# Multiplying a dense adjacency matrix in pairs of tiles, and moving the normalisation off GpSimd

## Chip, cores and metric

The kernel runs on one core of a Trainium2 chip. The metric is the device time of one execution in microseconds, from launch to end; the profile's span runs from the first to the last instruction of a profiled execution and is a little shorter.

## What is computed

A graph layer with a residual connection and a layer normalisation. `adj` is 8192 x 8192 in fp32 (268 MB), `x` is 8192 x 64.

```python
h = x @ W                       # 8192 x 64
y = x + (adj @ h + b)
m = mean(y, axis=-1); v = var(y, axis=-1)
out = (y - m) / sqrt(v + 1e-5)
```

## The kernel before

**Tiles.** The rows of `adj` are worked in 64 tiles of 128 rows, 4.19 MB each; four tiles make a block of 512 rows, 16 blocks. TensorE contracts over partitions, so `adj` must stand with its columns on the partitions. The kernel gets there in two steps. GpSimd loads each tile with four indirect DMAs (`load`, L377), each 128 partitions x 2048 elements (1 MB): partition quarter `a` holds the column quarter `a` of 32 rows. VectorE then turns each such part in place by 32 x 32 squares (L294, `STREAM_TRANSPOSE`), after which a slice of 32 elements from each of the four parts (`chunk`) has 128 columns of `adj` on the partitions and 128 rows as its elements. The tiles live in a `ring` of five slots in SBUF.

**Multiplying.** For each tile TensorE runs 64 chunks (L189): the stationary operand is `h[:, chunk, :]`, 128 x 64, the moving one the turned chunk, 128 x 128. Even and odd chunks go to the two column halves of the array and to two halves of the PSUM bank `acc[n % 2]`. The trace counts two matmul instructions and two weight loads for each such product. `add_x` (L198) adds `x` into the same sums. ScalarE takes the finished tile out of PSUM with the bias (L158) into `sum_t`. When a block of four tiles is there, `to_rows` (L206) turns it back to rows and adds the two halves, by products with the constant `fold`, in the middle of the next block's first tile.

**Normalising.** VectorE reads the rows (`row_stats`, `row_moments`, L258 to L269): statistics, a copy `y`, and moments. GpSimd then makes the reciprocal deviation by a power of -0.5 (L338 to L342), subtracts the mean and multiplies (`centre`, `scale`, L245 and L251) and SyncE stores the block. On GpSimd's queue this work, `normalise(b)`, stands behind the loads of tile 4b + 11. `row_stats(b)` on VectorE waits until the block before it is `centred`.

**Order around the ring.** GpSimd issues the loads of tile n when tile n - 5 is multiplied (L370). TensorE starts on tile n when its four parts are turned. The queues of the engines are in order.

**The start.** SyncE loads `x` into the fifth ring slot, GpSimd fills constants (L323 to L336) and index lists (L356, L362), and only then issues the first load. TensorE transposes `x` and multiplies it by `W` to get `h`, with ScalarE copying; the fifth slot can be loaded when that is done.

**The end.** The last two tiles (62 and 63, `LATE = 2`) are loaded in four lots of 512 columns each, four DMAs a lot with rows of 2 KB (L385), so that turning and multiplying can start on a lot. The last block is normalised tile by tile (`tile_stats`, `tile_scale`, L271 to L291), with the power on GpSimd (L393 to L399), between the turns on VectorE.

Of the kernel before, what the change touches and what calls it, by code (L numbers as in the profile page):

```python
# [5 lines left out]
def gnn_residual_layernorm(nc: bass.Bass, x: bass.AP, adj: bass.AP, w: bass.AP, bias: bass.AP, out: bass.AP):  # L6
# [8 lines left out]

    fp32 = mybir.dt.float32
    uint32 = mybir.dt.uint32
    ALU = mybir.AluOpType
    ACT = mybir.ActivationFunctionType

    P = 128
# [10 lines left out]
    WIDTH = 512  # L32
    LOTS = QUAD // WIDTH
    CPL = WIDTH // SQ
# [7 lines left out]
    LATE = 2  # L42
    END = TILES - LATE
    assert XP == 2 * SQ and CHUNKS == XP and SPT * QUAD >= XP * F and LOTS == SPT

    ctx = ExitStack()
    with ctx:
# [14 lines left out]
        piece = sb("piece", [P, LATE * LOTS * SPT], uint32)  # L62
# [6 lines left out]
        y = sb("y", [P, TPB, F])  # L69
        centred = sb("centred", [P, TPB, F])  # L70
        normed = sb("normed", [P, 2, TPB, F])
        stats = sb("stats", [P, TPB, 6])
        moments = sb("moments", [P, TPB, 2])
        var_eps = sb("var_eps", [P, TPB])
        rstd = sb("rstd", [P, TPB])
        eps = sb("eps", [P, TPB])
        minus_half = sb("minus_half", [P, TPB])

# [3 lines left out]
        h_ps = [pb(f"h_ps{g}", [P, GROUP * 2 * F]) for g in range(2)]  # L82

# [6 lines left out]
        lot_landed = [[sem(f"lot_landed{i}_{k}") for k in range(LOTS)] for i in range(LATE)]  # L90
# [11 lines left out]
        y_ready = sem("y_ready")  # L102
# [3 lines left out]
        centred_ready = sem("centred_ready")  # L106
        normed_ready = sem("normed_ready")
        last_stored = sem("last_stored")
# [3 lines left out]
        adj_pieces = adj.rearrange("n (a w) -> (n a) w", a=NQ * LOTS)  # L112
        out_v = out.rearrange("(b p t) k -> b p t k", b=BLOCKS, t=TPB)
        out_tile = out.rearrange("(b t p) k -> b t p k", b=BLOCKS, t=TPB)[LAST]
        def lots(n):

            return ring[:, n % RING, :, :].rearrange("p s w -> p (s w)").rearrange(
                "p (k s w) -> p k s w", k=LOTS, s=SPT)

# [3 lines left out]
        def _(sp):  # L123
# [4 lines left out]
            for t in range(TPB):  # L128
                sp.wait_ge(normed_ready, LAST + t + 1)
                sp.dma_start(out_tile[t], normed[:, LAST % 2, t, :]).then_inc(last_stored, 16)  # L130
# [5 lines left out]
        def _(act):  # L136
# [16 lines left out]
            for n in range(TILES):  # L153
                b, t = divmod(n, TPB)
                act.wait_ge(tile_done, n + 1)
                if t == 0 and b >= 2:
                    act.wait_ge(rows_ready, b - 1)
# [4 lines left out]
        def _(pe):  # L162
# [38 lines left out]
            def to_rows(b):  # L201
                pe.wait_ge(sum_left, (b + 1) * TPB)
                if b >= 2:
                    pe.wait_ge(y_ready, b - 1)
# [220 lines left out]
```

## Time and profile before

| | us |
|---|---|
| median of 3 runs | 689.2 (689.07 to 689.25) |
| profiled execution, device time | 688.43 |
| its span | 686.6 |
| TensorE busy (share) | 556.2 (81%) |
| VectorE busy (share) | 606.8 (88%) |
| GpSimd busy (share) | 308.2 (45%) |
| ScalarE busy (share) | 35.6 (5%) |

PE is TensorE, PEld its weight loads, DVE is VectorE, ACT ScalarE, POOL GpSimd, SP SyncE. Busy time does not say what bounds a stage; for that the rows below show who waits for whom, and how busy the 16 DMA engines are in a stretch. "PEclk" is the granted share of TensorE's full clock. Records of the DMA that issues a load (`DMA_INDIRECT`) show GpSimd's time to issue, not the transfer.

### The profile page before, as it was taken

Reading aid. Unit: us, or ns where it says so; the run is one execution under the profiler, and the core shown is the slowest. Engines: PE = TensorE matmul, PEld = TensorE weight load, DVE = VectorE, ACT = ScalarE, POOL = GpSimd, SP = SyncE. Lnnn points to the kernel's source line nnn. Section 1 sums busy time; section 2 is a strip of 40 time slices with the busy share of each in tenths; the row PEclk is TensorE's granted clock in tenths of the full one; section 3 lists DMA queues with packets and bytes.
Section 4 is the critical chain, followed back from the end, with each engine's and each line's share of the span. In section 5 each row is a group of like instructions: output and inputs, shape, how many; then the busy total and the mean of one; then the engine's idle time right before and its main releaser. Section 6 shows DMA issues by size and latency. Waiting matters only on the chain.

```text
span 686.6 us, 18630 instructions
## 1 busy us (share of the span) xinstructions
PE 556.2 (81%) x8768; PEld 538.3 (78%) x8768; DVE 606.8 (88%) x412; ACT 35.6 (5%) x105; POOL 308.2 (45%) x373
## 2 busy tenths in 40 slices
PE   4987888788797878879788778879879797876974
PEld 4886888788797877879778778869779787776963
DVE  2899998989899898989999899999999899999584
ACT  3300000000000000000000000000000000000000
POOL 7644344344525335443434534343452532547731
PEclk9999999999999999999999999999999999999998
DMA  8999999999999999999999999999999999999930
GB/s 316 424 420 421 421 418 422 419 419 422 419 419 422 420 421 421 418 420 420 420 421 420 421 420 421 421 421 421 419 419 420 421 420 419 421 421 413 364 147 6
DMA packets 41468, 273.86 MB, mean 399 GB/s; under 512 B 5552, under 2 KB 7472, under 8 KB 9520
## 3 DMA queue, kind: packets, MB, share of 16 engines
q0 software_dynamic: 38272, 268.45, 94.4%
q1 hardware_dynamic: 2880, 4.20, 1.7%
q8 instruction: 68, 1.11, 0.7%
q10 hardware_dynamic: 240, 0.03, 0.0%
q14 instruction: 8, 0.07, 0.0%
HBM read 270.57 MB, written 2.10 MB: 397 GB/s over the span
## 4 chain that ended last, share of the span: by engine, by line
DMA 57%; PE 14%; POOL 12%; DVE 10%; issue 5%; DVEq 1%; POOLq 0%; ACT 0%
DMA ring<-in_adj_dram,quarter 57%; PE acc L189 13%; DVE ring L294 9%; POOL ring L377 7%; POOL ring L385 4%; PE rows_ps L206 1%; DVEq L266 1%; DVE stats L262 0%; DVE moments L268 0%; PE acc L198 0%; POOL quarter L356 0%; POOL piece L362 0%; DVE y L263 0%; POOL rstd L342 0%; POOL centred L245 0%
## 5 line engine op out<-in xcount | busy, mean ns | idle before, releaser
L294 DVE STREAM_TRANSPOSE ring<-ring 128x2048 f32<-128x2048 f32 (+1 forms) x257 | 586.2, 2294 | 59.9 <-DMA ring<-in_adj_dram,quarter 58.6
L189 PE MATMUL acc<-ring,h 128*64 128x128 f32 x8192 | 508.7, 285 | 110.7 <-DVE ring L294 108.9
L189 PEld LDWEIGHTS acc<-ring,h 128*64 128x64 f32 x8192 | 485.0, 144 | 124.3 <-issue 101.8
L377 POOL DMA_INDIRECT ring<-in_adj_dram,quarter x248 | 234.0, 943 | 334.1 <-PE acc L189 275.4
L158 ACT ACTIVATE sum_t<-acc,bias_col 128x128 f32<-128x128 f32 x64 | 23.5, 367 | 625.7 <-PE acc L189 625.7
L385 POOL DMA_INDIRECT ring<-in_adj_dram,piece x32 | 30.3, 946 | 12.7 <-issue 9.4
L206 PE MATMUL rows_ps<-fold,sum_t 128*128 128x64 f32 x120 | 31.2, 403 | 0.0
L206 PEld LDWEIGHTS rows_ps<-fold,sum_t 128*128 128x128 f32 x120 | 29.1, 327 | 2.6 <-issue 2.6
L198 PE MATMUL acc<-x_t,ident 128*64 128x64 f32 x256 | 22.5, 233 | 0.0
L198 PEld LDWEIGHTS acc<-x_t,ident 128*64 128x64 f32 x256 | 20.7, 147 | 0.0
L170 PE MATMUL acc<-ident,ring 128*64 128x128 f32 x128 | 9.6, 313 | 8.8 <-DMA ring<-in_x_dram 8.8
L262 DVE BATCH_NORM_STATS2 stats<-rows_ps 128x6 f32<-128x64 f32 x60 | 8.8, 205 | 8.7 <-POOL centred L245 8.7
L342 POOL TENSOR_TENSOR rstd<-var_eps,minus_half 128x4 f32<-128x4 f32 x15 | 15.7, 1046 | 1.2
L170 PEld LDWEIGHTS acc<-ident,ring 128*64 128x64 f32 x128 | 8.6, 161 | 9.5 <-issue 8.8
L251 POOL TENSOR_TENSOR normed<-centred,rstd 128x256 f32<-128x256 f32 x15 | 9.2, 613 | 1.9
L245 POOL TENSOR_TENSOR centred<-y,moments 128x256 f32<-128x256 f32 x15 | 9.1, 606 | 0.0
L395 POOL TENSOR_TENSOR var_eps<-moments,eps 128x1 f32<-128x1 f32 x4 | 0.8, 189 | 17.5 <-DVE moments L280 17.5
L180 PE MATMUL h_ps<-w,x_t 128*128 128x128 f32 x64 | 7.5, 278 | 1.0 <-ACT x_t L144 1.0
L180 PEld LDWEIGHTS h_ps<-w,x_t 128*128 128x128 f32 x64 | 7.4, 191 | 1.2 <-issue 1.2
L268 DVE BATCH_NORM_AGGREGATE moments<-stats 128x2 f32<-128x6 f32 x60 | 5.7, 157 | 1.4
L144 ACT COPY x_t<-acc 128x128 f32<-128x128 f32 x32 | 6.2, 280 | 8.8 <-PE acc L170 8.4
L263 DVE COPY y<-rows_ps 128x256 f32<-128x256 f32 x15 | 6.0, 400 | 0.0
(26 smaller groups left out, 23.2 us busy)
## 6 DMA issues: line engine op xcount, KB each, us to landing
ring<-in_adj_dram,quarter POOLq DMA_INDIRECT x248, 33.7
ring<-in_x_dram SPq DMA_DIRECT2D x1, 2048.0 KB, 7.9
out_dram<-normed SPq DMA_DIRECT2D x15, 128.0 KB, 7.1
ring<-in_adj_dram,piece POOLq DMA_INDIRECT x32, 16.5
out_dram<-normed SPq DMA_DIRECT2D x4, 32.0 KB, 1.8
w<-in_L_gnn_W_dram ACTq DMA_DIRECT2D x2, 16.0 KB, 7.4
bias_col<-in_L_gnn_b_dram ACTq DMA_DIRECT2D x1, 0.2 KB, 6.9
```

What stands on the lines that cost most here:

```text
L158: nc.scalar.activation(sum_t[:, b % 2, t * P:(t + 1) * P], acc[n % 2][:, 0:P], ACT.Identity, bias=bias_col[:, 0:1]).then_inc(sum_left, 1)
L170: last = nc.tensor.matmul(xt_ps[g % 2][e * F:(e + 1) * F, n * P:(n + 1) * P], x_sb[:, e * SQ + g * GROUP + n, :], ident[:, :], start=True, ...
L180: last = nc.tensor.matmul(h_ps[g % 2][:, n * 2 * F:(n + 1) * 2 * F], x_t[:, g * GROUP + n, :, :].rearrange("k a r -> k (a r)"), w2[:, :, : ...
L189: return nc.tensor.matmul(acc[n % 2][e * F:(e + 1) * F, 0:P], h[:, chunk, :], rows, start=(chunk < 2), stop=(chunk >= CHUNKS - 2))
L198: nc.tensor.matmul(at, ident[:, e * F:(e + 1) * F], x_t[:, v:v + VPT, a, :], start=False, stop=False)
L206: last = nc.tensor.matmul(rows_ps[b % 2][:, t, :], sum_t[:, b % 2, :].rearrange("m (p t) -> m t p", t=TPB)[:, t, :], fold[:, :], start=Tru ...
L245: eng.tensor_tensor(centred[:, :, :], y[:, :, :], moments[:, :, 0:1].to_broadcast([P, TPB, F]), ALU.subtract).then_inc(centred_ready, 1)
L251: eng.tensor_tensor(normed[:, b % 2, :, :], centred[:, :, :], rstd[:, :].rearrange("p (t a) -> p t a", a=1).to_broadcast([P, TPB, F]), ALU ...
L294: return nc.vector.transpose(at, at)
L342: pool.tensor_tensor(rstd[:, :], var_eps[:, :], minus_half[:, :], ALU.pow).then_inc(rstd_ready, 1)
L377: pool.indirect_dma_start(ring[:, n % RING, s, :], None, adj_quarters, bass.IndirectOffsetOnAxis(ap=quarter[:, j:j + 1], axis=0),).then_in ...
L385: pool.indirect_dma_start(lots(n)[:, k, s, :], None, adj_pieces, bass.IndirectOffsetOnAxis(ap=piece[:, j:j + 1], axis=0),).then_inc(lot_la ...
```

## The change

- Tiles 0 to 55 are multiplied in 28 pairs: one matmul per chunk covers two ring slots, 256 columns, into one bank of `acc`. Where the two tiles are in slots 4 and 0 (`spills`, every fifth pair), two matmuls of 128 columns are made instead, the second into the bank `spill`. A pair is done, taken out by ScalarE and given back to the ring as a whole (`tile_done` rises by two, `done_with`). `to_rows` stands after a quarter of a pair's chunks.
- Tiles 56 to 63 are multiplied singly.
- The block's normalisation: VectorE makes statistics straight from PSUM, without the copy `y`, and later `shift` = -mean x deviation (`row_shift`); ScalarE makes the output as scale x rows + shift, four activations from PSUM (`normalise`); GpSimd keeps the addition of eps and the power (`block_rstd`). `to_rows` of a block waits for ScalarE's reads of the same PSUM bank two blocks earlier.
- The last block: four PSUM places `late_ps`, no copy. Tiles 0 and 1 of it get their power from GpSimd behind all loads, tiles 2 and 3 on VectorE: a first guess from the bits and three Newton steps (`tile_rstd`), then one operation for the result (`tile_apply`).
- Tile 62 is loaded in two lots of 1024 columns, tile 63 in lots of 512, 512, 512, 256 and 256. VectorE turns 1024 elements at a time there and waits for each DMA by itself.
- At the start GpSimd fills the index list first, issues two loads, and then fills the constants; the lists for the lots follow after tile 4's loads.

The core of the diff:

```diff
+    LOTS = {TILES - 2: (1024, 1024), TILES - 1: (512, 512, 512, 256, 256)}
+    END = TILES - len(LOTS)
+    PAIRS = (TILES - 2 * TPB) // 2
+    PAIRED = 2 * PAIRS
+        def spills(i):
+            return 2 * i % RING == RING - 1
+        def done_with(n):
+            return n // 2 * 2 + 2 if n < PAIRED else n + 1
...
+            def normalise(b):                              # ScalarE
+                act.wait_ge(shift_ready, b + 1)
+                for t in range(TPB):
+                    last = nc.scalar.activation(normed[:, b % 2, t, :], rows_ps[b % 2][:, t, :], ACT.Identity,
+                                                bias=shift[:, b % 2, t:t + 1], scale=rstd[:, b % 2, t:t + 1])
...
+            def multiply_pair(i, chunk):                   # TensorE
+                if second > first:
+                    rows = ring[:, first:second + 1, :, at].rearrange("p i s w -> p (i s) w")
+                    return nc.tensor.matmul(acc[i % 2][e * F:(e + 1) * F, 0:2 * P], h[:, chunk, :], rows, ...)
+                nc.tensor.matmul(acc[i % 2][e * F:(e + 1) * F, 0:P], h[:, chunk, :], ring[:, first, :, at], ...)
+                return nc.tensor.matmul(spill[e * F:(e + 1) * F, 0:P], h[:, chunk, :], ring[:, second, :, at], ...)
...
             def row_stats(b):                              # VectorE
-                nc.vector.tensor_copy(y[:, :, :], rows_ps[b % 2][:, :, :]).then_inc(y_ready, 1)
+            def row_shift(b):
+                dve.wait_ge(rstd_ready, b + 1)
+                nc.vector.scalar_tensor_tensor(shift[:, i, :], moments[:, :, 0], -1.0, rstd[:, i, :],
+                                               ALU.mult, ALU.mult).then_inc(shift_ready, 1)
+            def tile_rstd(t):
+                nc.vector.tensor_scalar(late_var[:, t:t + 1], late_moments[:, t, 1:2], EPS, None, ALU.add)
+                nc.vector.tensor_scalar(half_var[:, :], late_moments[:, t, 1:2], EPS, 0.5, ALU.add, ALU.mult)
+                nc.vector.tensor_scalar(halved[:, :], late_var[:, t:t + 1].bitcast(int32), 1, None,
+                                        ALU.logical_shift_right)
+                nc.vector.tensor_scalar(root[0][:, :].bitcast(int32), halved[:, :], -1, MAGIC, ALU.mult, ALU.add)
+                for i in range(STEPS):                     # 3, each step waits for the one before
+                    nc.vector.tensor_scalar(slope[:, :], root[i][:, :], root[i][:, 0:1], half_var[:, 0:1], ...)
+                    nc.vector.tensor_scalar(to, slope[:, :], 1.5, root[i][:, 0:1], ALU.subtract, ALU.mult)
...
+                if b < BLOCKS - 2:                         # VectorE, behind the turns of tile n = 4 b + t
+                    if t == 2 and b >= 2:
+                        row_shift(b - 2)
+                    if t == 2 and b > 0:
+                        row_stats(b - 1)
+                elif b == BLOCKS - 2:
+                    if t == 1:
+                        row_shift(b - 2)
+                        row_stats(b - 1)
+                elif t == 0:
+                    row_shift(b - 2)
+                elif t == 1:
                     row_stats(b - 1)
+            for n in LOTS:
+                for k, at, width, lot in lots(n):
+                    subs = TURN // width
+                    for s in range(0, SPT, subs):
+                        for landed in lot_landed[n, k][s:s + subs]:
+                            dve.wait_ge(landed, 16)
+                        turn(lot[:, s:s + subs, :].rearrange("p s (c r) -> p s c r", r=SQ)).then_inc(lot_turned, 1)
+                    if (n, k) == (END, 0):
+                        tile_moments(0)
+                    elif (n, k) == (END, 1):
+                        row_shift(LAST - 1)
+                        tile_apply(0)
+                    elif (n, k) == (END + 1, 0):
+                        tile_moments(1)
+                    elif (n, k) == (END + 1, 1):
+                        tile_apply(1)
+                    elif (n, k) == (END + 1, 3):
+                        tile_moments(2)
+            tile_rstd(2)
+            tile_apply(2)
+            tile_moments(3)
+            tile_rstd(3)
+            tile_apply(3)
...
+            load_part(0, 0)                                # GpSimd
+            load_part(0, 1)
             pool.memset(w2[:, :, :], 0.0).then_inc(rest_zeroed, 1)
...
+            for n in range(END):
+                    pool.wait_ge(tile_done, done_with(n - RING))
+                if n >= 11 and (n - 11) % TPB == 0:
+                    block_rstd((n - 11) // TPB)
+            for n in LOTS:
+                pool.wait_ge(tile_done, done_with(n - RING))
+                if n == END:
+                    block_rstd(LAST - 2)
+                for k, at, width, place in lots(n):
+                    for s in range(SPT):
+                        pool.indirect_dma_start(place[:, s, :], ...).then_inc(lot_landed[n, k][s], 16)
+            block_rstd(LAST - 1)
+            for t in range(POOLED):                        # tiles 0 and 1 of the last block
...
```

## Rows read from the trace of the kernel before

**Rows 1.** The page: span, and busy time of each engine.

```profile
span 686.6 us, 18630 instructions
...
PE 556.2 (81%) x8768; PEld 538.3 (78%) x8768; DVE 606.8 (88%) x412; ACT 35.6 (5%) x105; POOL 308.2 (45%) x373
```

**Rows 2.** Stretch in the middle; columns: PE, PEld, DVE, ACT, POOL, PEclk, DMA share, GB/s.

```profile
200.00:240.00 40.00, 33.48 (x542) 32.39 (x540) 37.15 (x26) 1.47 (x4) 18.22 (x22) 0.96 1.01 420
```

**Rows 3.** Timeline of VectorE: start, length, line; in brackets the idle time before it.

```profile
30.95 2.31 DVE L294 STREAM_TRANSPOSE ring<-ring 128x2048 f32<-128x2048 f32 x1 [0.17 <-DMA ring<-in_adj_dram,quarter]
...
602.08 2.31 DVE L294 STREAM_TRANSPOSE ring<-ring 128x2048 f32<-128x2048 f32 x1 [0.16 <-DMA ring<-in_adj_dram,quarter]
...
642.88 2.31 DVE L294 STREAM_TRANSPOSE ring<-ring 128x2048 f32<-128x2048 f32 x1 [0.52 <-DMA ring<-in_adj_dram,quarter]
```

**Rows 4.** DMA queues on the page: packets, MB, share of 16 engines.

```profile
q8 instruction: 68, 1.11, 0.7%
```

**Rows 5.** Stretches at the end of the load, all engines.

```profile
646.00:650.00 4.00, 4.00 (x68) 3.76 (x66) 0.00 (x0) 0.00 (x0) 3.09 (x4) 1.00 0.90 327
650.00:654.00 4.00, 3.35 (x60) 3.11 (x56) 0.14 (x1) 0.37 (x1) 3.46 (x6) 1.00 0.83 304
654.00:658.00 4.00, 0.39 (x4) 0.42 (x6) 3.91 (x11) 0.00 (x0) 2.97 (x5) 0.93 0.57 223
658.00:662.00 4.00, 4.00 (x44) 3.76 (x42) 3.87 (x6) 0.00 (x0) 0.74 (x2) 0.64 0.56 216
662.00:664.00 2.00, 2.00 (x41) 2.00 (x39) 2.00 (x3) 0.00 (x0) 0.00 (x0) 1.00 0.31 102
```

**Rows 6.** Timeline: GpSimd's last load issue and VectorE's wait for it.

```profile
650.92 0.95 POOL L385 DMA_INDIRECT ring<-in_adj_dram,piece  x1 [0.30 <-issue]
...
653.86 0.62 DVE L262 BATCH_NORM_STATS2 stats<-rows_ps 128x6 f32<-128x64 f32 x4 [8.67 <-POOL centred L245]
```

**Rows 7.** Timeline: from the last turn to the last arithmetic.

```profile
672.54 2.36 DVE L294 STREAM_TRANSPOSE ring<-ring 128x1024 f32<-128x1024 f32 x2
...
676.30 0.37 ACT L158 ACTIVATE sum_t<-acc,bias_col 128x128 f32<-128x128 f32 x1 [8.68 <-PE acc L189]
...
677.20 0.23 DVE L277 BATCH_NORM_STATS2 stats<-rows_ps 128x6 f32<-128x64 f32 x1 [0.54 <-PE rows_ps L214]
...
677.64 0.18 DVE L280 BATCH_NORM_AGGREGATE moments<-stats 128x2 f32<-128x6 f32 x1
677.86 0.28 DVE L282 TENSOR_SCALAR centred<-y,moments 128x64 f32<-128x64 f32 x1
...
678.82 0.25 DVE L290 TENSOR_SCALAR normed<-centred,rstd 128x64 f32<-128x64 f32 x1 [0.68 <-POOL rstd L398]
```

**Rows 8.** Start: first load, first product, and the stretch of 6 to 14 us.

```profile
6.10 1.20 POOL L377 DMA_INDIRECT ring<-in_adj_dram,quarter  x1 [0.30 <-POOL piece L362]
...
27.52 0.44 PE L189 MATMUL acc<-ring,h 128*64 128x128 f32 x4 [0.68 <-ACT h L150]
...
6.00:14.00 8.00, 5.21 (x60) 5.02 (x62) 1.97 (x1) 2.16 (x12) 6.07 (x7) 1.00 0.90 329
```

**Rows 9.** Timeline of tiles: rows of a block, one tile, GpSimd's answer, a burst at low clock.

```profile
598.25 2.08 PE L206 MATMUL rows_ps<-fold,sum_t 128*128 128x64 f32 x8
...
604.90 6.97 PE L189 MATMUL acc<-ring,h 128*64 128x128 f32 x124
...
612.14 0.95 POOL L385 DMA_INDIRECT ring<-in_adj_dram,piece  x1 [3.24 <-PE acc L189]
...
657.62 0.70 PE L189 MATMUL acc<-ring,h 128*64 128x128 f32 x4 [4.26 <-DVE ring L294]
...
658.28 3.19 PE L189 MATMUL acc<-ring,h 128*64 128x128 f32 x30
```

**Rows 10.** VectorE: four moments in a row; turns of 1024 elements, by form.

```profile
605.32 0.38 DVE L268 BATCH_NORM_AGGREGATE moments<-stats 128x2 f32<-128x6 f32 x4
...
L294 DVE STREAM_TRANSPOSE ring<-ring 128x1024 f32<-128x1024 f32 x2 | 2.4, 1212 | 0.0
```

More of the change, by code:

```diff
@@ L41, in gnn_residual_layernorm @@
     LAST = BLOCKS - 1
-    LATE = 2
-    END = TILES - LATE
-    assert XP == 2 * SQ and CHUNKS == XP and SPT * QUAD >= XP * F and LOTS == SPT
+    LOTS = {TILES - 2: (1024, 1024), TILES - 1: (512, 512, 512, 256, 256)}
+    END = TILES - len(LOTS)
+    PAIRS = (TILES - 2 * TPB) // 2
+    PAIRED = 2 * PAIRS
+    TURN = 1024
+    POOLED = 2
+    STEPS = 3
+    MAGIC = 0x5F3759DF - (1 << 31)
+    assert XP == 2 * SQ and CHUNKS == XP and SPT * QUAD >= XP * F
+    assert all(sum(widths) == QUAD for widths in LOTS.values())
     ctx = ExitStack()
@@ L61, in gnn_residual_layernorm @@
         quarter = sb("quarter", [P, TILES * SPT], uint32)
-        piece = sb("piece", [P, LATE * LOTS * SPT], uint32)
+        piece = sb("piece", [P, sum(len(widths) for widths in LOTS.values()), SPT], uint32)
         x_t = sb("x_t", [P, SQ, NQ, SQ])
@@ new lines, in _ @@
+                    for chunk in range(CHUNKS):
+                        last = multiply(n, chunk, ring[:, n % RING, :, chunk * SQ:(chunk + 1) * SQ])
+                        if chunk == 1:
+                            add_x(n, acc[n % 2])
+                        elif chunk == CHUNKS // 2 and t == 0 and b > 0:
+                            to_rows(b - 1)
+                        elif chunk == CHUNKS // 4 and b == LAST and t > 0:
+                            tile_to_rows(t - 1)
+                else:
+                    for k, at, width, lot in lots(n):
+                        pe.wait_ge(lot_turned, lot_turns[n, k])
+                        for c in range(width // SQ):
+                            last = multiply(n, at // SQ + c, lot[:, :, c * SQ:(c + 1) * SQ])
+                            if k == 0 and c == 1:
+                                add_x(n, acc[n % 2])
+                            elif k == 0 and c == 8:
+                                tile_to_rows(t - 1)
@@ L390, in _ @@
-                if n >= 11 and (n - 11) % TPB == 0:
-                    normalise((n - 11) // TPB)
-            normalise(LAST - 1)
-            for t in range(TPB):
-                pool.wait_ge(moments_ready, LAST + t + 1)
-                pool.tensor_tensor(var_eps[:, t:t + 1], moments[:, t, 1:2], eps[:, t:t + 1],
+                            place[:, s, :], None, adj.rearrange("n (a w) -> (n a) w", w=width),
+                            bass.IndirectOffsetOnAxis(ap=piece[:, lot, s:s + 1], axis=0),
+                        ).then_inc(lot_landed[n, k][s], 16)
```

294 lines of the change are left out of this document (162 added, 132 removed).

## The prediction

> **What bounds the kernel now.** I read the page first: of a span of 686.6 us TensorE is busy 556.2 and VectorE 606.8 [rows 1], so both look close to the limit. The stretches in the middle show otherwise: there the DMA engines are busy 1.01 of the time at 420 GB/s [rows 2], and VectorE, with 37.15 of 40 us, still waits before nearly every turn for the part it is to turn. So the bulk is set by the load of `adj`: 4.19 MB a tile. The pace is read from VectorE's rows, for there the last part of a tile is turned as soon as it has landed: tile 1 at 30.95, tile 57 at 602.08, tile 61 at 642.88 [rows 3]. That is 611.93 us for 60 tiles, 10.20 us each, where 420 GB/s would give 9.99. The missing 0.2 us a tile shows at the end of the stream. From 646 to 664 the share falls through 0.90 and 0.83 to 0.57, 0.56 and 0.31 [rows 5]: some engines have run out while others still carry parts of every tile. The idle share adds up to 4 x (0.10 + 0.17 + 0.43 + 0.44) + 2 x 0.69 = 5.9 us of all 16 engines, or 11.9 us each if it is eight that finish early. A tile is complete when its slowest engine is done, so those that lag set the pace.
>
> What delays them I read from the queues: instructions are themselves fetched by DMA, 68 packets and 0.7% of 16 engines [rows 4], 0.007 x 16 x 686.6 = 77 us of one engine's time. Spread over eight engines that is 9.6 us each, near the 11.9 above. That it is these eight is my inference; no row names an engine.
>
> Then the end. The last `adj` bytes move shortly after 664, for which I take 664.4 [rows 5], the last arithmetic ends at 678.82 + 0.25 = 679.07 [rows 7], and 7.5 us of store and end follow. Ahead of it VectorE stood 8.67 us, until 653.86, for `centred`, which GpSimd wrote only after the last of 32 load issues at 650.92 [rows 6]. The turns of the last two tiles therefore ran behind their data: the last ended at 672.54 + 2.36 = 674.90, ten us after it.
>
> **The change, part by part.** Sums are made against the profiled execution, 688.43 us (span 686.6 and 1.83 around it); the median of the runs shown is 689.2, 0.77 above it, and the gain is taken off that.
>
> Start. The first two loads are now issued after four constant fills and four index fills, by my count at about 2.3 instead of 6.10 us [rows 8]; the remaining fills (1.7 us) follow, and loads go on at about 6.7 against 8.85. But `x` occupies the DMA until about 8, so most of this lead only competes with it. What can be won is what was not moved between 6 and 14 us: 8 x (1 - 329/420) = 1.7 us [rows 8], if all gaps close; 0.5 if part of it is the small packets of that stretch. I take 1.1. The weights are loaded some 4 us later and `x` about one; the first product started at 27.52 [rows 8] and must now wait for tile 1 anyway, turned at 30.95 + 2.31 = 33.26 in the old kernel [rows 3], so that neither is on the path.
>
> Pairs. A tile's 124 matmul instructions take 6.97 us, 56 ns each [rows 9]; at twice the columns I take twice that, so a pair of `adj` products lasts 2 x 7.3 = 14.6 us, plus 2.1 for `to_rows` in every other pair, plus about 2.0 for a low clock at its start (below): 16.6 to 18.7 us in a period of 20.4. TensorE was not the bound, so this is worth nothing by itself. Pairs give both ring slots back together, and later. When tile 2i+1 has landed, three tiles are still queued, 30.6 us of work. The pair starts 2.5 us later (one turn) and ends at 21.2 at the latest; GpSimd issues 0.27 us after (604.90 + 6.97 against 612.14) [rows 9]. That leaves nine us of queued transfers on the lagging engines. On those that run up to 12 us ahead the queue will sometimes be empty; they wait for the others in any case.
>
> Instructions. Of 128 `adj` matmul instructions a tile, 22 pairs that lie in neighbouring slots keep 128 a pair, 6 pairs that wrap round the ring keep 256, 8 single tiles 128 each: 5,376 instead of 8,192, and as many weight loads less. 5,632 of 18,630 instructions [rows 1] go, 30% of the fetches: 0.30 x 77 = 23 us of engine time, 2.9 us on each of eight engines. Bounds: nothing, if the lag has another cause, and 4 if all 11.9 us and a little more are fetches. I take 2.9.
>
> Normalising. VectorE loses the copy into `y` and gains a tiny `shift`; ScalarE gains four scaled copies a block, at most 4 x 0.37 us by its 128x128 form [rows 7], against a period of 41, in front of no eviction that TensorE needs soon. GpSimd keeps two small operations a block. No queue here is near its limit, so zero. One new order: on VectorE, behind tile 57's turns stand `row_shift(12)` and `row_stats(13)`, which need a GpSimd step behind tile 59's loads and TensorE's rows of block 13. By the pair times above they come about 2.5 us late; VectorE has 10.2 - 9.3 = 0.9 us a tile to recover it.
>
> Last tiles. In two tiles of 2 KB rows the stream took (664.4 - 642.88) / 2 = 10.8 us a tile against 10.2. Tile 62 goes to 4 KB rows (I take 10.4), tile 63 partly to 1 KB, for which there is no row: 10.8 to 12, taken 11.2. Together zero, within 0.8. GpSimd starts on tile 62 when tile 57 is multiplied. The singles begin behind the last pair, so I put that 12.5 us after tile 57's turn; it was 611.87 - 604.39 = 7.5. Of the 5 us, 28 issues of 1.25 us (the pitch of 31 from 612.14 to 650.92) instead of 32 make good all, `block_rstd(13)` in front costs 1.3 again, and the issues end about when tile 62 has landed. `block_rstd(14)` then takes 1.3 more. VectorE leaves tile 61 about 3.6 us behind its landing (one turn, `row_stats`, some lateness), needs eight turns of 1.21 us [rows 10] and a `tile_moments`, 10.3 us, for tile 62, which lands in 10.4, and so reaches the `row_shift(14)` that needs GpSimd 3.5 us behind the landing, two us after it is served. So the 8.67 us stall goes, and what is late next is VectorE itself: from 3.5 + 0.5 (`shift`, `tile_apply`) eight turns of 9.7 us, two `tile_moments` at 0.6 and a `tile_apply` bring its last turn to 15.2 us after tile 62, 4.0 after tile 63.
>
> Behind it. The last turn, eight chunks on TensorE, eviction and row product took 677.20 - 674.90 = 2.3 us [rows 7] and are as long as before. `tile_rstd` on VectorE replaces the trip to GpSimd: from the end of the moments (677.82) to the product at 678.82 it was 1.0 us. Nine steps that each wait for the last, at 0.22 us (677.64 to 677.86), are 2.0; at a quarter more, 2.5; back to back, 0.1 each (four in 0.38 [rows 10]), 0.9. I take 2.0. It runs for tile 2 beside TensorE's last chunks, for tile 3 on the path. From the last turn to the end are 2.3 + 0.6 + 2.0 + 0.25 = 5.2 us against 4.2. So the arithmetic ends 4.0 + 5.2 = 9.2 us after the last load, against 679.07 - 664.4 = 14.7: 5.5 gained. Bounds: 9.4 if VectorE keeps up with the landings (last turn 1.2 after tile 63) and the steps take 0.1; 1.5 if GpSimd keeps it waiting four us after all.
>
> The Trainium skill speaks of such small steps: its page "VectorE: DVE Perf Modes", section "The TRN2 errata", gives 58 cycles at 0.96 GHz plus the elements for a step in SBUF, an estimate of 0.06 us. By it the nine would take 0.6 us and the end come 1.4 earlier, at 678.3; the row of 0.18 us for two values per lane [rows 7] speaks against it, so I keep the row.
>
> Sum: 1.1 + 2.9 + 0 + 5.5 = 9.5 us. 689.2 - 9.5 = **679.7 us**.
>
> **The rivals.** (a) The end is given back: GpSimd's last issue slips, and VectorE stands at `row_shift(14)` as it now stands at `row_stats`. For it: the issue order is still loads first. Against it: four issues fewer and two us of slack. With four us of stand and half of the instruction term it gives 1.1 + 1.5 + 1.5 - 0.8 = 3.3 gained, about 685.9. (b) The fetches are not the cause of the lag: 689.2 - 6.6 = 682.6, inside the range. (c) Slower: TensorE stays at the low clock. Behind a gap of 4.26 us its 30 instructions took 3.19 us, 106 ns each [rows 9], with the granted clock at 0.64 on the mean of that stretch, so mostly at the lower of its two levels, 1.2 of 2.4 GHz [rows 5]; in the middle the mean was 0.96 [rows 2]. Pairs lengthen the gaps from about 2.5 to 4 us and more, so many pairs may begin so. One such start costs 0.70 + 3.19 - 34 x 0.056 = 2.0 us, and the nine above cover it. If a whole pair ran so, it would last 28 us, with `to_rows` 32; the lagging engines' queue runs dry once a pair takes over 30.6 - 2.5 - 0.3 = 27.8. Every other pair would then lose 4 us, 14 times: 56 us, near 736. It decides only if the clock stays down through nearly all of a pair, and no stretch of the trace shows that.
>
> The rule that speaks for (c) is in the skill's page "TensorE: Matmul & The Clock Gate", section "HAM oscillation": bursts between waits for loads start each time at the half clock. The trace agrees for one gap, 4.26 us, and the burst behind it was at the full clock again after 662, 0.64 and then 1.00 [rows 5].
>
> **How the numbers follow.** Forecast with (b) in it 0.84, (a) 0.08, (c) 0.05, other mishaps 0.03. Best ends: 1.7 + 4 + 0.8 + 9.4 = 15.9 gained, 673.3; worst 0.5 + 0 - 0.8 + 1.5 = 1.2, at 688.0. All four at once are unlikely either way: the range is 674.0 to 686.5, which takes in (a) and (b). About 0.2%, 1.4 us, is what a measurement can tell from no change. Faster 0.88, the same 0.05, slower 0.07.
>
> **What the profile would show.** Right: the pace of last parts near 10.15 us a tile; about 13,000 instructions and 47 instruction packets; a shorter stretch of half-busy DMA; middle slices at 420 GB/s as before; no wait of VectorE for GpSimd over two us in the end; last arithmetic some 9 us behind the last load. Wrong: gaps in the DMA share between pairs, a granted clock of 0.5 through whole pairs, a `tile_rstd` of 4 us, or a stand of VectorE before tile 63.

## The result, and the profile after

The changed kernel takes **670.77 us** (median, 670.51 to 670.90) against 689.13 before: a ratio of 0.9733, 95% interval 0.9716 to 0.9750. The forecast was 679.7 with a range of 674.0 to 686.5. The direction was right; the gain, 18.4 us, is nearly twice the 9.5 forecast, and the time lies below the range.

The page of the kernel after: the span and the busy times that answer to [rows 1], and the instruction queue that answers to [rows 4].

```profile
span 668.9 us, 13015 instructions
...
PE 547.1 (82%) x5952; PEld 438.6 (66%) x5952; DVE 607.5 (91%) x431; ACT 47.2 (7%) x143; POOL 288.2 (43%) x355
...
q8 instruction: 46, 0.75, 0.5%
```

The middle of the kernel after, the stretch of [rows 2] (columns: PE, PEld, DVE, ACT, POOL, PEclk, DMA share, GB/s):

```profile
200.00:240.00 40.00, 33.13 (x280) 23.91 (x279) 37.57 (x26) 2.14 (x6) 16.37 (x18) 0.91 1.01 421
```

The middle is as it was: the DMA engines full at 421 GB/s, TensorE and VectorE with time to spare, and the granted clock a little lower than the 0.96 of before. Nothing was gained or lost there that a bandwidth figure would show. The pace of last parts, read from VectorE's timeline as in [rows 3], does show it: tile 1's last part, tile 61's, and then the last turn of all and the last arithmetic.

```profile
29.62 2.31 DVE L404 STREAM_TRANSPOSE ring<-ring 128x2048 f32<-128x2048 f32 x1 [0.15 <-DMA ring<-in_adj_dram,quarter]
...
637.21 2.31 DVE L404 STREAM_TRANSPOSE ring<-ring 128x2048 f32<-128x2048 f32 x1 [0.22 <-DMA ring<-in_adj_dram,quarter]
...
659.01 1.25 DVE L404 STREAM_TRANSPOSE ring<-ring 128x1024 f32<-128x1024 f32 x1
...
663.86 0.23 DVE L368 BATCH_NORM_STATS2 late_stats<-late_ps 128x6 f32<-128x64 f32 x1 [1.07 <-PE late_ps L297]
...
666.64 0.34 DVE L400 TENSOR_SCALAR late_normed<-late_ps,late_moments,late_rstd 128x64 f32<-128x64 f32 x1
```

Tile 1 is turned at 29.62 instead of 30.95, and 60 tiles take 607.59 us, 10.127 each instead of 10.199. The last arithmetic ends at 666.64 + 0.34 = 666.98. The stretches in which the load runs out, after and (two finer cuts than [rows 5]) before:

```profile
648.00:652.00 4.00, 4.00 (x72) 3.76 (x69) 4.00 (x6) 1.39 (x5) 0.00 (x0) 1.00 1.01 368
652.00:656.00 4.00, 4.00 (x80) 4.00 (x78) 3.97 (x7) 0.37 (x1) 0.74 (x2) 1.00 0.58 219
656.00:657.00 1.00, 1.00 (x16) 0.76 (x14) 1.00 (x2) 0.00 (x0) 0.00 (x0) 1.00 0.59 190
657.00:658.00 1.00, 1.00 (x24) 1.00 (x22) 1.00 (x2) 0.00 (x0) 0.00 (x0) 1.00 0.34 121
658.00:658.50 0.50, 0.50 (x14) 0.50 (x10) 0.50 (x1) 0.00 (x0) 0.00 (x0) 1.00 0.12 33
658.50:659.00 0.50, 0.50 (x14) 0.50 (x12) 0.47 (x3) 0.00 (x0) 0.00 (x0) 1.00 0.00 0
```

```profile
664.00:664.50 0.50, 0.50 (x14) 0.50 (x12) 0.50 (x1) 0.00 (x0) 0.00 (x0) 1.00 0.06 20
664.50:665.00 0.50, 0.50 (x14) 0.50 (x11) 0.50 (x2) 0.00 (x0) 0.00 (x0) 1.00 0.00 0
```

The last bytes of `adj` move until about 658.4 after and 664.4 before. The half-empty stretch is shorter: 4 x 0.42 + 0.41 + 0.66 + 0.5 x 0.88 = 3.2 us of idle DMA time where the prediction counted 5.9.

And one view that the prediction never opened, the closing instructions of each engine. Before, then after (first the duration in ns three times, as smallest, median and largest of one, then the start in us):

```profile
L47 PEldq DRAIN  x1: 485/485/485, 676.7 to 676.7; - x1
L47 POOLq DRAIN  x1: 8183/8183/8183, 678.1 to 678.1; - x1
L47 DVEq DRAIN  x1: 263/263/263, 678.9 to 678.9; - x1
L47 SPq COMPARE_BRANCH  x1: 33/33/33, 680.6 to 680.6; - x1
```

```profile
L54 POOLq DRAIN  x1: 9271/9271/9271, 653.0 to 653.0; - x1
L54 SPq COMPARE_BRANCH  x1: 33/33/33, 668.5 to 668.5; - x1
```

GpSimd closes with a drain that takes 8 to 9 us. Before, GpSimd computed the last tile's `rstd`, so the drain began at 678.1 and ran to 686.3, and the span ended at 686.6, although SyncE had seen the last store land by 680.6. After, GpSimd's last operation is tile 61's `rstd`; its drain runs from 653.0 to 662.3 behind other work, and the span ends 0.4 us after SyncE is through, 1.9 us after the last arithmetic. Before, the time from the last arithmetic to the end of the span was 7.5 us.

So the 17.7 us between the two profiled executions (688.43 and 670.71) divide like this:

| stretch | before | after | gained | forecast |
|---|---|---|---|---|
| to tile 1's last part | 30.95 | 29.62 | 1.3 | 1.1 |
| 60 tiles, to tile 61's last part | 611.93 | 607.59 | 4.3 | 2.9 |
| last two tiles, to the last bytes of `adj` | 21.5 | 21.2 | 0.3 | 0 |
| last bytes to last arithmetic | 14.7 | 8.6 | 6.1 | 5.5 |
| last arithmetic to the end of the span | 7.5 | 1.9 | 5.6 | 0 |

The medians lie 0.6 further apart than the profiled executions.

### The profile page after: what moved, and what is told of

Same layout as the page of the kernel before. It is cut to its first block, busy times and chain, and to the rows that moved or that the text cites. A ratio compares the mean times of both kernels' runs of the same rounds, so it can differ in the third digit from the quotient of the medians.

```text
span 668.9 us, 13015 instructions
## 1 busy us (share of the span) xinstructions
PE 547.1 (82%) x5952; PEld 438.6 (66%) x5952; DVE 607.5 (91%) x431; ACT 47.2 (7%) x143; POOL 288.2 (43%) x355
## 4 chain that ended last, share of the span: by engine, by line
PE 43%; DMA 37%; POOL 9%; DVE 7%; issue 4%; ACT 0%; POOLq 0%; DVEq 0%
DMA ring<-in_adj_dram,quarter 37%; PE acc L263 25%; POOL ring L458 8%; DVE ring L404 7%; PE acc L265 5%; PE h_ps L267 5%; PE rows_ps L290 4%; PE acc L272 3%; PE acc L281 1%; POOL quarter L452 0%; POOL rstd L484 0%; DVE slope L388 0%; PE late_ps L297 0%; PE h_ps L281 0%; PE h_ps L297 0%
## 5 line engine op out<-in xcount | busy, mean ns | idle before, releaser
L263 PE MATMUL acc<-ring,h 128*64 128x256 f32 x2816 | 342.7, 399 | 83.0 <-DVE ring L404 82.3
L263 PEld LDWEIGHTS acc<-ring,h 128*64 128x64 f32 x2816 | 231.3, 145 | 176.4 <-issue 92.0
L265 PE MATMUL acc<-ring,h 128*64 128x128 f32 x768 | 87.7, 282 | 18.4 <-DVE ring L404 18.4
L267 PE MATMUL h_ps<-ring,h 128*64 128x128 f32 x768 | 86.8, 279 | 0.0
L265 PEld LDWEIGHTS acc<-ring,h 128*64 128x64 f32 x768 | 59.5, 140 | 21.2 <-issue 16.0
L272 PE MATMUL acc<-ring,h 128*64 128x128 f32 x1024 | 61.2, 278 | 4.8 <-DVE ring L404 4.8
L272 PEld LDWEIGHTS acc<-ring,h 128*64 128x64 f32 x1024 | 58.5, 140 | 6.0 <-issue 4.3
L267 PEld LDWEIGHTS h_ps<-ring,h 128*64 128x64 f32 x768 | 60.7, 142 | 0.0
L214 ACT ACTIVATE sum_t<-acc,bias_col 128x256 f32<-128x256 f32 x22 | 10.4, 474 | 426.3 <-PE acc L263 377.6
L520 POOL DMA_INDIRECT ring<-in_adj_dram,piece x28 | 26.5, 948 | 8.4 <-issue 8.4
L199 ACT ACTIVATE normed<-rows_ps,shift,rstd 128x64 f32<-128x64 f32 x60 | 19.3, 409 | 1.8 <-DVE shift L363 1.8
L281 PE MATMUL acc<-x_t,ident 128*64 128x64 f32 x232 | 17.7, 264 | 0.0
L211 ACT ACTIVATE sum_t<-acc,bias_col 128x128 f32<-128x128 f32 x6 | 2.2, 367 | 110.5 <-PE h_ps L267 110.5
```

The source lines that it names most:

```text
L199: last = nc.scalar.activation(normed[:, b % 2, t, :], rows_ps[b % 2][:, t, :], ACT.Identity, bias=shift[:, b % 2, t:t + 1], scale=rstd[:, ...
L263: return nc.tensor.matmul(acc[i % 2][e * F:(e + 1) * F, 0:2 * P], h[:, chunk, :], rows, start=start, stop=stop)
L265: nc.tensor.matmul(acc[i % 2][e * F:(e + 1) * F, 0:P], h[:, chunk, :], ring[:, first, :, at], start=start, stop=stop)
L267: return nc.tensor.matmul(spill[e * F:(e + 1) * F, 0:P], h[:, chunk, :], ring[:, second, :, at], start=start, stop=stop)
L272: return nc.tensor.matmul(acc[n % 2][e * F:(e + 1) * F, 0:P], h[:, chunk, :], rows, start=(chunk < 2), stop=(chunk >= CHUNKS - 2))
L281: nc.tensor.matmul(at, ident[:, e * F:(e + 1) * F], x_t[:, v:v + VPT, a, :], start=False, stop=False)
```

## The experiments

Two theories stood against each other for the last line of that table. Either GpSimd's drain is work that begins with GpSimd's last operation and holds the end, or it merely waits for whatever else is still running and is the same time under another name. For the second line: either TensorE's instruction fetches slow the loads, or something else about the pairs does (their width, slots given back in twos). A packet of queue 8 carries 16 KB of instructions, read from the page: 0.75 MB in 46.

**The drain, put back.** The kernel after, with one operation on GpSimd that nothing needs:

```diff
+        scratch = sb("scratch", [P, 4])
...
+            pool.wait_ge(late_moments_ready, TPB)
+            pool.memset(scratch[:, :], 0.0)
```

> The changed kernel with one GpSimd operation more: a memset of four unused values per lane, behind a wait for the moments of the last tile. Nothing else waits for it. In the changed kernel GpSimd's last operation starts at 653.1 us and its closing drain (9.3 us) is over at 662.3, while the span ends at 668.9; in the kernel before, the closing drain began with its last operation at 678.1, took 8.2 us, and the span ended with it at 686.6. If the drain is what sets the end (theory D), the memset at about 664.4 brings the span to 664.4 + 8.2 to 9.3, so 672.6 to 673.9, and the time to 674.5 to 675.7. If the end is a fixed time behind the last store or the last arithmetic, as the prediction had it, the time stays at 670.8.

Measured: 673.87 us (673.66 to 674.12). Its closing rows:

```profile
L54 POOLq DRAIN  x1: 7378/7378/7378, 664.5 to 664.5; - x1
L54 DVEq DRAIN  x1: 384/384/384, 666.8 to 666.8; - x1
L54 SPq DRAIN  x1: 7/7/7, 668.8 to 668.8; - x1
```

The last arithmetic ends at 667.09, as in the kernel after, and SyncE is through at 668.8. GpSimd drains from 664.5 to 671.8, three microseconds past SyncE, with no other engine at work, and the span ends at 672.1. A fill of 0.10 us cost 3.1 us.

**The drain, taken from the kernel before.** The last two tiles' `rstd` on VectorE, by the steps of `tile_rstd`; all else as before:

```diff
+            tile_rstd(TPB - 2)
...
+            tile_rstd(TPB - 1)
...
-            for t in range(TPB):
+            for t in range(2):
```

> The kernel before with one part of the change: the deviation of the last two tiles by steps on VectorE instead of the power on GpSimd. The arithmetic gets longer, by 1.3 us a tile as the changed kernel has it (2.34 against 1.0), so the last product comes at about 681.4 instead of 679.07. By theory D GpSimd's last operation is then that of tile 1 at 670.3, its drain is over by 679.6 and hidden, and the span ends two us behind the last product, at 683.3: time about 685.9, 3.3 faster. If the end is a fixed 7.5 us behind the arithmetic, the time is about 691.5.

Measured: 685.73 us against 688.62 for the kernel before on the same chip, ratio 0.9959 (0.9945 to 0.9973). The arithmetic now ends later, and the span earlier:

```profile
681.19 0.26 DVE L323 TENSOR_SCALAR normed<-centred,rstd 128x64 f32<-128x64 f32 x1
```

```profile
L47 POOLq DRAIN  x1: 8188/8188/8188, 670.1 to 670.1; - x1
```

681.45 against 679.07: with VectorE's steps for two tiles the arithmetic ends 2.4 us later than with the trip to GpSimd. The drain runs from 670.1 to 678.3, hidden, and the span ends at 683.4. A slower computation gained 2.9 us because it let GpSimd stop earlier. The drain theory's numbers were missed by 0.6 and 0.2 us; the other theory's, 670.8 and 691.5, by 3 and 6.

**All products at 128 columns.** The kernel after, pairs kept, but each pair as two products a chunk into two banks (`spills`, the first cut below, holds for every pair):

```diff
-            return 2 * i % RING == RING - 1
+            return True
...
-                if second > first:
-                    rows = ring[:, first:second + 1, :, at].rearrange("p i s w -> p (i s) w")
-                    return nc.tensor.matmul(acc[i % 2][e * F:(e + 1) * F, 0:2 * P], h[:, chunk, :], rows,
-                                            start=start, stop=stop)
...
-                return nc.tensor.matmul(spill[e * F:(e + 1) * F, 0:P], h[:, chunk, :], ring[:, second, :, at],
+                return nc.tensor.matmul(h_ps[i % 2][e * F:(e + 1) * F, 0:P], h[:, chunk, :], ring[:, second, :, at],
```

> The changed kernel with the pairs kept as pairs in every wait, release and eviction, but each product made as two of 128 columns (the form of the wrapped pairs, the second halves in two banks by turns). 5,632 instructions more, so 68 fetch packets instead of 46. If the fetches delay the engines that carry them (theory F), the pace goes back from 10.13 to 10.20 us a tile, tile 61's last part is turned at about 641.5 instead of 637.2, and the time is about 675.1. If the better pace came with the release in pairs or with less work on GpSimd and VectorE, the time stays within half a us of 670.8. TensorE has some 15 to 18 us of work in 20 either way.

Measured: 674.86 us (674.49 to 674.95), with tile 1's last part turned at 29.52 and tile 61's at 641.33 (the second of the two turns in this row of VectorE's timeline), and the 68 instruction packets of before on its page:

```profile
639.02 4.64 DVE L400 STREAM_TRANSPOSE ring<-ring 128x2048 f32<-128x2048 f32 x2 [1.55 <-DMA ring<-in_adj_dram,quarter]
```

```profile
q8 instruction: 68, 1.11, 0.7%
```

611.81 us for 60 tiles: 10.197 each, the pace of the kernel before. The loads in pairs, the ring and GpSimd's part were those of the kernel after; ScalarE takes each pair out in two steps instead of one. TensorE was no busier than in the kernel after (32.84 of 40 us against 33.13), so its time is not what was lost:

```profile
200.00:240.00 40.00, 32.84 (x529) 32.18 (x527) 37.33 (x26) 2.44 (x8) 16.21 (x18) 0.91 1.01 420
```

What remains is the number of instructions or the width.

**Instructions added, width kept.** 49 products of one column in every pair, into a bank not otherwise used until the last block:

```diff
+                    if chunk >= 8 and chunk % 8 != 7:
+                        nc.tensor.matmul(late_ps[3][0:F, 0:1], h[:, chunk, :], h[:, chunk, 0:1], start=True, stop=True)
```

> The kernel after, wide products kept, with 49 products of one column more in every pair, into a bank that nothing reads until the last block: 5,488 TensorE products more, nearly as many as the pairing took away. If it is the fetching of TensorE's instructions that takes time from the loads, the pace goes back to about 10.20 us a tile and the time comes to 674.5 to 675.5 (the narrow run: 674.86), with about 68 instruction packets in queue 8. If it is the width of the products itself, or what each wide product does to the buffers, the time stays at 670.3 to 671.3 (a pair takes some 6 us longer and still less than the 20 us in which its two tiles land).

Measured: 690.99 us (690.16 to 692.12). The middle says why it tells nothing about fetching:

```profile
200.00:240.00 40.00, 40.00 (x457) 32.48 (x454) 36.57 (x26) 1.80 (x6) 16.07 (x18) 1.00 1.00 406
```

TensorE is busy all 40.00 us and the load falls to 406 GB/s: TensorE became the bound. My expectation had the pair 6 us longer and still inside the 20 us, from a pair of 14; a pair with `to_rows` takes 19.4 in the kernel after (below). So it was tried again with 21 such products (`chunk % 8 in (1, 4, 6)`), beside the kernel after on one chip:

> The kernel after, unchanged, as the measure for the three runs beside it on the same chip: 670.8, within 1 us.

> As the run with 49 one-column products a pair, but with 21, so that a pair stays about 2 us under the time in which its two tiles land: 2,352 TensorE instructions more than in the kernel after, about 9 more instruction packets in queue 8 (55). By the price that the narrow run gives (4.1 us for 5,632 instructions), fetching costs 1.7 us: 1.2 to 2.2 above the kernel after, and the last part of tile 61 turned as much later. If only the width counted, or the run with 49 was slow for the time of TensorE alone: within 0.4 of the kernel after.

Measured: the kernel after 670.70 (670.51 to 670.88), the run with 21 products 673.27 (671.97 to 674.06). The profiled execution is the lowest of the five, 671.97. Its middle (the columns as above) is at full rate again, tile 1's and tile 61's last parts are turned at 29.48 and 638.40, and queue 8 has ten packets more:

```profile
200.00:240.00 40.00, 35.64 (x358) 27.05 (x359) 36.90 (x26) 2.13 (x6) 16.38 (x19) 0.96 1.01 420
```

```profile
638.40 2.31 DVE L406 STREAM_TRANSPOSE ring<-ring 128x2048 f32<-128x2048 f32 x1 [0.20 <-DMA ring<-in_adj_dram,quarter]
```

```profile
q8 instruction: 56, 0.92, 0.6%
```

That is 10.149 us a tile against (637.38 - 30.03) / 60 = 10.122 in the run of the kernel after beside it: 1.6 us over 60 tiles, where 1.7 were expected. The products are as wide as in the kernel after, so the width is not what slowed this run. But the median is 2.6 us above the kernel after, outside the 1.2 to 2.2 expected: the other four executions were 1.0 to 2.1 us longer than the profiled one, and what was longer in them no trace shows. That the longer pairs of this run (35.64 us of 40 against 33.13) took part in it is not ruled out. The runs whose pace can be read this way line up by packets:

| kernel | packets, queue 8 | us a tile |
|---|---|---|
| after; again; one fill more; lots of 512; late start; again | 46 | 10.127; 10.122; 10.124; 10.133; 10.124; 10.121 |
| 21 small products a pair | 56 | 10.149 |
| all products narrow | 68 | 10.197 |
| before | 68 | 10.199 |
| before, `rstd` on VectorE | 69 | 10.197 |

In all of these the packets go with the number of TensorE's instructions. That the fetching costs the time, and not something else that grows with that number, is the reading that fits; no run parts the two.

**Fetches of another engine.** 300 queue drains on SyncE behind each of the 15 block stores:

```diff
+                for _ in range(300):
+                    sp.drain()
```

> The changed kernel with 4,500 instructions more on SyncE, 300 queue drains behind each block's store, where nothing waits for them. TensorE's instructions and their width stay. Theory F in its general form (whatever engine fetches, the DMA engines that carry the fetches lag): 17 to 18 packets more, at 4.34 us for 22 packets some 3.4 us, so about 674.2 if they fall on the engines that lag already; if they fall on the other eight, the pace stays and only the half-busy stretch at the end gets shorter, 670.8 to 671.5. If what counts is the width of TensorE's products and no fetch at all, 670.8 and the same half-busy stretch.

Measured: 692.63 us (692.38 to 692.93), far beyond every expectation, and confounded. SyncE was still in its drains at 687.2, long after the last arithmetic at 678.83 + 0.34 = 679.17, so that the last stores were late. But the arithmetic itself ended 12.2 us later than in the kernel after, and its page shows SyncE's fetches in a queue of their own (8 packets in the kernel after):

```profile
q8 instruction: 46, 0.75, 0.4%
q10 hardware_dynamic: 240, 0.03, 0.0%
q14 instruction: 43, 0.35, 0.1%
```

Tile 61's last part was turned at 649.41, 12.2 us late: 35 packets more of 8 KB went with three times the loss that 22 packets of 16 KB made. Whether the fetches did this or the block stores that SyncE issued late, the times don't tell apart. The trace's completion records speak for the fetches: each load reports 16 completions, and of those of tile 61's last part 15 came within 2.5 us and one 8.7 us after the first. By then 30 of the packets had come, whose own time adds up to 9.4 us; on one engine that is most of the 12.2. That it was one engine is an inference.

**GpSimd's order at the end of the kernel before.** `normalise(13)` ahead of the last two tiles' issues instead of behind them:

```diff
+                if n == END:
+                    normalise(LAST - 2)
...
-                if n >= 11 and (n - 11) % TPB == 0:
+                if 11 <= n < END and (n - 11) % TPB == 0:
```

> The kernel before with one thing moved: GpSimd normalises block 13 ahead of issuing the last two tiles' loads instead of behind them. If the end of the kernel before was the 8.67 us for which VectorE stood at GpSimd's normalising while the last parts lay landed, then the last turn comes at 667 to 668 in place of 672.5, the last product at about 671.6 to 673, GpSimd's closing drain of 7.4 to 8.2 us behind it, and the time is 681 (679.5 to 682.5). If the stall stood beside something else that ends as late (TensorE, the landing), the time stays within 1 us of the kernel before, 687.6 to 689.6.

Measured: 687.07 us (685.41 to 687.86) against 688.37, ratio 0.9974 (0.9962 to 0.9985): 1.3 us, not 7. VectorE's wait moved from block 13 to block 14, whose normalising was still behind the issues:

```profile
658.29 0.23 DVE L277 BATCH_NORM_STATS2 stats<-rows_ps 128x6 f32<-128x64 f32 x1 [7.40 <-POOL normed L251]
```

GpSimd's queue of 32 issues, 1.25 us each, is what VectorE stood behind, whichever block's work came after it. The 8.67 us of [rows 6] were its symptom.

**The lots of before.** The kernel after with both last tiles in four lots of 512 columns:

```diff
-    LOTS = {TILES - 2: (1024, 1024), TILES - 1: (512, 512, 512, 256, 256)}
+    LOTS = {TILES - 2: (512, 512, 512, 512), TILES - 1: (512, 512, 512, 512)}
```

> The kernel after with both last tiles in four lots of 512 columns, as before the change. By the forecast's term (0, at most 0.8 either way): 670.0 to 671.6. If the narrow last lots are worth something, because the products and turns left after the last landing are of 512 instead of 256 columns, and GpSimd issues four loads more: 671.6 to 673.5.

Measured: 677.21 us (676.90 to 677.79), 6.4 above the kernel after; all theories missed. Tile 61's last part is turned at 637.84, 0.6 late, and then:

```profile
652.30 0.16 DVE L363 SCALAR_TENSOR_TENSOR shift<-moments,rstd 128x4 f32<-128x4 f32 x1 [6.37 <-POOL rstd L484]
```

Four issues more put `block_rstd(14)` at 651.23 instead of about 645.5, and VectorE asks for it behind tile 62's second lot, which with lots of 512 comes at half of the tile. In the kernel after the same `row_shift` runs at 649.72 with no wait. So the new lots are worth 6.4 us in this kernel, not through the width of the last lot but by keeping GpSimd out of VectorE's way.

**The first loads behind the constants.**

```diff
-            load_part(0, 0)
-            load_part(0, 1)
             pool.memset(w2[:, :, :], 0.0).then_inc(rest_zeroed, 1)
...
+            load_part(0, 0)
+            load_part(0, 1)
```

> The kernel after with the first two loads issued behind the constants, as before the change. If the start is a plain shift of the whole load stream, 1.3 us more: 671.8 to 672.4, with tile 1's last part turned near 30.9. If the stream catches up, because it has a bound of its own later: 670.3 to 671.3.

> The same kernel as the earlier run with the first two loads behind the constants, now beside the kernel after on one chip. By the profile of that run (first load issued 1.95 us later, tile 1's last part turned 0.34 us later): 0.2 to 0.6 us above the kernel after. By the forecast's reading of the start as a shift: 1.3 above or more.

Measured: 672.98 (670.92 to 674.78), then 672.20 (671.05 to 673.05) beside 670.70: 1.5 more in the second. In the first, the profiled execution was the 670.92 one, with tile 1's last part at 29.96; in the second it was a 672.39, with 31.66 against 30.03. In both profiled executions the end moved with tile 1, as far as a difference of a few tenths in the first can show it: a late start isn't made up. With the first load issued at 4.6 us the executions spread over 3.9 and 2.0 us, with it at 2.7 over 0.4; whether it is tile 1 that varies so, and why, no trace shows.

**A version for the tail.** In the kernel after the chain of what ended last runs from tile 61 through TensorE without a gap (start, length, engine and line):

```profile
637.21 2.32 DVE ring L404
639.67 0.44 PE acc L272 x4
...
656.67 6.27 PE acc L272 x110
662.96 0.38 ACT sum_t L223
663.38 0.45 PE late_ps L297 x2
```

TensorE's 23 us for three tiles are on that chain. So it was given tile 61 earlier and less to do beside it: tile 61 in two lots, block 14's rows ahead of tile 60, and the `rstd` ahead of GpSimd's last four issues; and a two-column index list for the first loads.

```diff
+    LOTS = {TILES - 3: (1024, 1024), TILES - 2: (1024, 1024), TILES - 1: (512, 512, 512, 256, 256)}
...
+                    if t == 0 and b == LAST:
+                        to_rows(b - 1)
                     pe.wait_ge(part_turned, (n + 1) * SPT)
...
+                    if (n, k) == (TILES - 1, len(LOTS[n]) - 1):
+                        block_rstd(LAST - 1)
+                        pooled_rstd(0)
```

> The kernel after with three edits for its tail, where TensorE was busy without a gap from tile 60 on: block 14's rows made in the gap ahead of tile 60 instead of inside it, tile 61 in two lots, and GpSimd computing block 14's and tile 60's rstd ahead of its last four loads instead of behind them; and the index list of the first two loads made first. If TensorE is what ends the tail, its last product comes 1.0 to 1.6 us earlier, and the time is 1.0 to 1.9 below the kernel after. If VectorE or the landing ends it, within 0.4 of the kernel after.

Measured: 670.30 us (670.01 to 670.70) against 670.70, ratio to the kernel before 0.9731 (0.9718 to 0.9744): at most 0.4 better. TensorE began tiles 62 and 63 two to three us earlier, and VectorE's turns of tile 63 then waited for their data:

```profile
656.21 1.25 DVE L406 STREAM_TRANSPOSE ring<-ring 128x1024 f32<-128x1024 f32 x1 [0.32 <-DMA ring<-in_adj_dram,piece]
658.23 1.25 DVE L406 STREAM_TRANSPOSE ring<-ring 128x1024 f32<-128x1024 f32 x1 [0.78 <-DMA ring<-in_adj_dram,piece]
```

The chain of what ended last now goes through that landing, so the tail hangs on the pace of the load.

## Why the prediction was right in sign and wrong in size

**The end of the span: the step that failed.** "7.5 us of store and end follow" was taken as a constant: measured once in the kernel before, carried over, with no bound in the range. 5.6 of the 7.5 were GpSimd's drain. The reading that was missing is plain: the last store was issued by about 679.4 and seen landed at 680.6, and the span ended at 686.6. Something else held those six microseconds, and the prediction never asked which engine finished last, although the change takes GpSimd out of the end. With it the sum would have been 9.5 + 5.6 = 15.1 and the time 674.1, just inside the range as it stood.

**Fetches: right cause, mis-sized.** 2.9 forecast, 4.3 measured. The packets came as counted (46 where 47 were forecast, 13,015 instructions), and the two experiments on TensorE that put packets back lost pace again. The term that was too small is the price of a packet: its own time on eight engines, 2.9 / 22 = 0.13 us of pace each; measured it is 4.3 / 22 = 0.20 and, with 21 small products a pair, 1.6 / 10 = 0.16. That eight engines lag, which the prediction inferred, the completion records of the kernel before bear out. The 16 completions of tile 1's last part lie between 29.3 and 30.9 us; of tile 61's, eight lie between 628.6 and 631.8 and eight between 641.0 and 642.9, some 12 us apart where 11.9 were worked out. (In the kernels with pairs the two groups stay about 4 us apart, with 46 packets and with 68, so the distance measures nothing there.) If the fetches fall on those eight, each cost its engine 1.3 to 1.6 us, and its packet took 1.07 in the trace. That they do, and what the rest is, no run here shows.

**The tail: right, by another balance.** 5.5 forecast, 6.1 measured. VectorE was forecast to run 4.0 us behind the last landing; its last turn ended at 660.26, 1.9 behind it. From tile 61's landing to that turn it waited for nothing, as forecast, and needed 23.1 us, where the forecast added up 10.4 + 15.2 = 25.6. From the last turn to the last arithmetic 5.2 were forecast and 6.7 passed, because TensorE, without a gap from tile 61 at 639.67 to 662.93, was the bound there, which the prediction had not considered. `tile_rstd` took 666.64 - 664.34 = 2.3 us for a forecast of 2.0: ten steps of 0.14 to 0.27 us, of which those that depend on each other start 0.18 to 0.31 apart. The estimate of 0.06 us a step from the Trainium skill, "VectorE: DVE Perf Modes", section "The TRN2 errata", would have put it at 0.6. The same section of the Trainium skill says that the row this comes from is too short for a single operation, with a measured fixed term of about 150 cycles; at 0.96 GHz that is an estimate of 0.16 us a step, 1.6 in all, nearer and still below the 2.3.

**The last two tiles: right in time, wrong about the lots.** Their stream took 21.2 us for a forecast of no change from 21.5. But the prediction sized the lots only by rows of DMA. It counted four issues fewer as making good a later start of GpSimd; the run with the old lots shows that without them the stall comes back with 6.4 us, the first rival nearly to the letter (it priced 4). The forecast's "two us of slack" at `row_shift(14)` was real and held: GpSimd had the `rstd` ready about 3 us before VectorE asked.

**The start.** 1.1 forecast, 1.3 measured; putting the loads back cost 1.5 beside the kernel after, and 2.2 in the run before that, against the kernel after on another chip.

**Pairs, normalising: nothing, as forecast.** The middle stayed at 421 GB/s. A pair with `to_rows` was sized at 18.7 us at most; here are the first and last parts of one in the kernel after, and the stretches over it, with the clock in the third column from the end:

```profile
233.39 1.12 PE L263 MATMUL acc<-ring,h 128*64 128x256 f32 x4 [5.89 <-DVE ring L404]
...
234.70 5.56 PE L263 MATMUL acc<-ring,h 128*64 128x256 f32 x30
...
242.19 10.57 PE L263 MATMUL acc<-ring,h 128*64 128x256 f32 x94
```

```profile
233.00:236.00 3.00, 2.61 (x19) 1.83 (x21) 2.64 (x3) 0.00 (x0) 2.50 (x3) 0.50 1.01 421
236.00:240.00 4.00, 4.00 (x26) 2.50 (x22) 3.83 (x2) 0.00 (x0) 2.15 (x3) 0.67 1.02 422
240.00:244.00 4.00, 4.00 (x28) 3.17 (x28) 3.75 (x8) 0.00 (x0) 0.00 (x0) 1.00 1.00 416
```

**The rival of the low clock** is seen here and costs nothing. Behind a gap of 5.89 us the clock is 0.50, the lower of its two levels, then 0.67 on the mean, then full. By the Trainium skill, "TensorE: Matmul & The Clock Gate", section "HAM oscillation", bursts between waits for loads start so; the trace agrees, with the 0.50 of this row. The pair takes 252.76 - 233.39 = 19.4 us, 0.7 over the bound given, and the DMA share stays at 1.00 to 1.02 throughout. The rival's point of decision, the clock staying low through a whole pair, was not reached in this pair, and on the mean of the whole kernel the granted clock was 0.92. Yet 19.4 in a period of 20.3 is close, as the run with 49 small products found out.

**The range** summed best ends to 673.3 and drew them in to 674.0. No end allowed for a term that the prediction had not named, and the whole of the shortfall below the range is smaller than that one term.

## What to carry to other kernels

Read the end of the span as work: from the last arithmetic to the last row ask which engine closes last, and let an engine with a long drain have its last operation early, even if another computes it more slowly. Where loads bound a kernel, count TensorE's instructions as load traffic, and where one engine both issues the loads and computes, count how many issues stand ahead of each result that others wait for; moving the result past one wait only moves the wait.

## What was unexpected of the hardware

- GpSimd's closing drain took 7.4 to 10.6 us from its last operation: 8.18 and 7.38 where it ended the span (the kernel before, and the kernel after with one fill more), 9.27 in the kernel after and 10.57 in the version for the tail, where it ran behind other work. Those of ScalarE, TensorE and VectorE took 0.26 to 0.49. Whether its loads or something else make it long was not tried.
- Instruction packets slow a saturated load by more than their share: 0.2% of the engines' time less gave 0.7% of pace.
- The lag of the kernel before falls on half of the 16 completions of each load: eight and eight, 12 us apart at tile 61.
- SyncE's instructions come over a queue of their own, in packets of 8 KB; 35 more of them went with 12.2 us of lost pace, in a run whose block stores were late too, and there one of 16 completions was behind the others.
